# q and k projected channels first: rotation partners by two ScalarE copies, turned rotation tables kept on chip

### What does this kernel compute?

```python
h = concat([cls_tok, cls_token, patchify(x) @ W_lin.T + b_lin], axis=1)   # (64, 198, 192)
n = layernorm(h)
q, k, v = split(n @ w_qkv.T, 3)                # each to (64, 12 heads, 198, 16)
rot(t) = t * cos + stack([-t_odd, t_even]) * sin                # rotary, per token and channel pair
a = softmax(rot(q * 16**-0.5) @ rot(k).T)
h = h + (a @ v) @ w_proj.T + b_proj
n = layernorm(h)
up, gate = split(bitlinear(n, w_in, g_in), 2)  # rms norm, 8-bit rounding of activations, ternary weights
h = h + bitlinear(silu(gate) * up, w_out, g_out)
```

### What was edited?

q and k are projected with the weights as the stationary operand and the normalised tile as the moving one: six products of 128 columns in place of two of 384, and the result has channels on partitions and tokens along the row. The weight columns are reordered on chip once, so that the two channels of a rotation pair stand 64 partitions apart. ScalarE copies the result three times: once as it is (128 partitions), and twice by halves of 64 partitions into the other half of a new tile qks, which is then the partner of each channel. GpSimd multiplies by cosine and sine tables that have been spread, transposed and stored on chip at the start, and adds the products straight into qkd. The transposes of q and k, their copy, and the tables' share of each tile's DMA load are gone; the placing DMA is issued in two halves.

```diff
-TABS = 6
-TAB = D + 2 * DH
+TABS = 5
+TAB = D
+WRAP = TOKENS + TILE
+HALF = 64
...
-        qkp = sb("qkp", [128, 2, QK])
         qkd = sb("qkd", [128, 2, GROUPS, TILE])
+        turned = sb("turned", [128, 2, WRAP])
...
+        raw_qk = yg[0:DC, :, 0:QK]
+        angles = u[0:TT, 0, 0:4 * DH].rearrange("p (w t e) -> p w t e", w=2, t=2)
+        spread = junk[0:TT, :].rearrange("p (w t n) -> p w t n", w=2, t=2)
...
-                sp.wait_ge(qkT_copied, i + 1)
+                sp.wait_ge(rope_done, i + 1)
...
-                    sp.dma_start(qkT[0:128:2, :, place:place + n],
-                                 qkd[:, i % 2, :, lo:lo + n]).then_inc(qk_placed[i % 2], 16)
+                    for a in range(2):
+                        sp.dma_start(qkT[2 * a:128:4, :, place:place + n],
+                                     qkd[HALF * a:HALF * a + HALF, i % 2, :, lo:lo + n]).then_inc(qk_placed[i % 2], 16)
...
+            def turn_tables():
+                pe.wait_ge(loaded_attn, ATTN_LOADS)
+                pe.wait_ge(angles_spread, 8)
+                k = take("tables", 1, tables_ready, 2)
+                for w in range(2):
+                    for t in range(2):
+                        last = pe.transpose(turn[:, k, (2 * w + t) * TT:(2 * w + t + 1) * TT], spread[:, w, t, :], ident[0:TT, 0:TT])
+                last.then_inc(tables_turned, 1)
+
             def project_qk(i):
+                if i == 0:
+                    pe.wait_ge(qk_weights, 6)
                 pe.wait_ge(xT_copied, i + 1)
-                k = take(("qk", i), 1, qk_copied, i + 1)
-                for c in range(2):
-                    last = pe.matmul(turn[:, k, 0:QK], xT[:, i % 2, c, :], wqkv[:, c, 0:QK],
-                                     start=(c == 0), stop=(c == 1))
+                k = take(("qk", i), 1, qk_copied, COPIES * (i + 1))
+                for g in range(GROUPS):
+                    for c in range(2):
+                        last = pe.matmul(turn[:, k, g * TILE:(g + 1) * TILE], wqkv[:, c, g * 128:(g + 1) * 128], xT[:, i % 2, c, :],
+                                         start=(c == 0), stop=(c == 1))
                 last.then_inc(qk_ready, 1)
-
-            def transpose_qk(i):
-                pe.wait_ge(rope_done, i + 1)
-                k = take(("qkT", i), 1, qkT_copied, i + 1)
-                for c in range(GROUPS):
-                    last = pe.transpose(turn[:, k, c * TILE:(c + 1) * TILE], qkp[:, i % 2, c * 128:(c + 1) * 128],
-                                        ident[:, :])
-                last.then_inc(qkT_ready, 1)
...
-                for i in tile_at(s - 4):
-                    transpose_qk(i)
...
-            def copy_qkT(i):
-                act.wait_ge(qkT_ready, i + 1)
-                if i >= 2:
-                    act.wait_ge(qk_placed[i % 2], qk_count(i - 2))
-                act.activation(qkd[:, i % 2, :, :], turn[:, bank_of["qkT", i], 0:QK].rearrange("p (g n) -> p g n", g=GROUPS),
-                               ACT.Copy).then_inc(qkT_copied, 1)
+                for a in range(2):
+                    own, other = slice(HALF * a, HALF * a + HALF), slice(HALF * (1 - a), HALF * (1 - a) + HALF)
+                    act.activation(qks[own, i % 2, :], turn[other, bank_of["qk", i], 0:QK], ACT.Copy).then_inc(qk_copied, 1)
+
+            def permute_weights():
+                act.wait_ge(raw_loaded, 16)
+                for c in range(2):
+                    for g in range(GROUPS):
+                        act.activation(wqkv[:, c, g * 128:(g + 1) * 128].rearrange("p (a d h) -> p a d h", a=2, h=2),
+                                       raw_qk[:, c, :].rearrange("p (h g d a) -> p g a d h", h=2, g=GROUPS, a=2)[:, g, :, :, :],
+                                       ACT.Copy).then_inc(qk_weights, 1)
+
+            def copy_tables():
+                act.wait_ge(tables_turned, 1)
+                two = turn[:, bank_of["tables"], 0:2 * TOKENS].rearrange("p (w n) -> p w n", w=2)
+                act.activation(turned[:, :, 0:TOKENS], two, ACT.Copy).then_inc(tables_ready, 1)
+                act.activation(turned[:, :, TOKENS:WRAP], two[:, :, 0:TILE], ACT.Copy).then_inc(tables_ready, 1)
...
+            permute_weights()
...
-                for i in tile_at(s - 3):
-                    copy_qkT(i)
...
+            def spread_angles():
+                pool.wait_ge(angles_loaded, 32)
+                for w in range(2):
+                    for t in range(2):
+                        for a in range(2):
+                            pool.tensor_copy(spread[:, w, t, HALF * a:HALF * a + HALF].rearrange("p (r f h) -> p r f h", r=4, h=2),
+                                             angles[:, w, t, a:DH:2].unsqueeze(1).unsqueeze(3).broadcast_to([TT, 4, DH // 2, 2]))\
+                                .then_inc(angles_spread, 1)
+
             def rotate(i):
-                pool.wait_ge(qk_copied, i + 1)
-                pool.wait_ge(tab_loaded[i % TABS], tab_count(i))
+                if i == 0:
+                    pool.wait_ge(tables_ready, 2)
+                at = TILE * i % TOKENS
+                cos, sin = (turned[:, w, at:at + TILE].unsqueeze(1).broadcast_to([128, GROUPS, TILE]) for w in range(2))
+                pool.wait_ge(qk_copied, COPIES * i + 1)
                 if i >= 1:
                     pool.wait_ge(rope_done, i)
-                shape = [128, 2 * HEADS, DH // 2, 2]
-                cos, sin = (tab[:, i % TABS, D + k * DH:D + (k + 1) * DH].rearrange("p (e f) -> p e f", f=2).unsqueeze(1).broadcast_to(shape)
-                            for k in range(2))
-                src = qk[:, i % 2, :].rearrange("p (h e f) -> p h e f", e=DH // 2, f=2)
-                pool.tensor_tensor(ropec[:, :].rearrange("p (h e f) -> p h e f", e=DH // 2, f=2), src, cos, ALU.mult)\
-                    .then_inc(rope_parts, 1)
-                pool.tensor_tensor(ropes[:, :].rearrange("p (h e f) -> p h e f", e=DH // 2, f=2), src[:, :, :, ::-1],
-                                   sin, ALU.mult).then_inc(rope_parts, 1)
+                pool.tensor_tensor(ropec[:, :].rearrange("p (g n) -> p g n", g=GROUPS),
+                                   qk[:, i % 2, :].rearrange("p (g n) -> p g n", g=GROUPS), cos, ALU.mult).then_inc(rope_parts, 1)
+                pool.wait_ge(qk_copied, COPIES * i + 3)
+                pool.tensor_tensor(ropes[:, :].rearrange("p (g n) -> p g n", g=GROUPS),
+                                   qks[:, i % 2, :].rearrange("p (g n) -> p g n", g=GROUPS), sin, ALU.mult).then_inc(rope_parts, 1)
                 pool.wait_ge(rope_parts, 2 * i + 2)
                 if i >= 2:
-                    pool.wait_ge(qkT_ready, i - 1)
-                pool.tensor_tensor(qkp[:, i % 2, :].rearrange("p (c d h) -> p h c d", c=GROUPS, h=2),
-                                   *(r[:, :].rearrange("p (h c d) -> p h c d", c=GROUPS, h=2) for r in (ropec, ropes)),
-                                   ALU.add).then_inc(rope_done, 1)
+                    pool.wait_ge(qk_placed[i % 2], qk_count(i - 2))
+                pool.tensor_tensor(qkd[:, i % 2, :, :].rearrange("p g n -> p (g n)"), ropec[:, :], ropes[:, :], ALU.add)\
+                    .then_inc(rope_done, 1)
```

More of the change, by code:

```diff
@@ L131, in qk_count @@
 def qk_count(i):
-    return sum(16 * len(pieces(TILE * n, TILE, QRING)) for n in range(i % 2, i + 1, 2))
+    return sum(2 * 16 * len(pieces(TILE * n, TILE, QRING)) for n in range(i % 2, i + 1, 2))
 def beyond(i):
@@ L163, in tab_count @@
 def tab_count(i):
-    return 16 * (i // TABS + 1) + (16 * (3 * len(token_runs(0)) - 1) if i % TABS == 0 else 0)
+    return 16 * (i // TABS + 1) + (16 * (len(token_runs(0)) - 1) if i % TABS == 0 else 0)
 def build(nc, ins, out):
@@ L205, in build @@
         qk = sb("qk", [128, 2, QK])
+        qks = sb("qks", [128, 2, QK])
         ropec = sb("ropec", [128, QK])
         ropes = sb("ropes", [128, QK])
-        qkp = sb("qkp", [128, 2, QK])
         qkd = sb("qkd", [128, 2, GROUPS, TILE])
+        turned = sb("turned", [128, 2, WRAP])
         qkT = sb("qkT", [128, 2 * GROUPS, QRING])
@@ L291, in build @@
         qk_ready = sem("qk_ready")
+        angles_loaded = sem("angles_loaded")
+        raw_loaded = sem("raw_loaded")
+        qk_weights = sem("qk_weights")
+        angles_spread = sem("angles_spread")
+        tables_turned = sem("tables_turned")
+        tables_ready = sem("tables_ready")
         qk_copied = sem("qk_copied")
@@ L295, in build @@
         qkT_cleared = sem("qkT_cleared")
-        qkT_ready = sem("qkT_ready")
-        qkT_copied = sem("qkT_copied")
         qk_placed = [sem(f"qk_placed{p}") for p in range(2)]
@@ L348, in build @@
         ATTN_LOADS = 16 * 6
+        COPIES = 3
         FFN_LOADS = 16 * 6
@@ L373, in load_tab @@
                 if i >= TABS:
-                    sp.wait_ge(rope_done, i - TABS + 1)
+                    sp.wait_ge(h_ready, i - TABS + 1)
                 at = TILE * i % TOKENS
@@ L380, in load_tab_parts @@
```

(16 more changed lines are left out.)

### What does the profiler show before the change?

How to read it: one execution, slowest core, us unless ns; L and a number is a source line. 1 busy time by engine, 2 the same in 40 slices (tenths; PEclk the granted TensorE clock), 3 DMA queues, 4 the chain that set the end, 5 groups by cost and what they waited for, 6 DMA issues and landing times.

```text
span 1211.0 us, 36796 instructions
## 1 busy us (share of the span) xinstructions
PE 1167.1 (96%) x12229; PEld 833.6 (69%) x12229; DVE 960.5 (79%) x2335; ACT 870.5 (72%) x1736; POOL 892.4 (74%) x1605
## 2 busy tenths in 40 slices
PE   7789999999999999999999999999999999999887
PEld 6566776776776776776776776776776766766556
DVE  3455787888888888888788888888888878888886
ACT  1235678777777777777777777777777787777786
POOL 3855688877777787777787777877777787776454
PEclk9999999999999999999999999999999999999999
DMA  8434443443434344344434433344343443322110
GB/s 223 128 92 112 110 116 94 119 122 93 117 97 122 109 124 111 100 130 113 124 89 118 119 103 108 93 127 117 109 120 94 123 123 108 92 81 66 42 50 30
DMA packets 203607, 129.18 MB, mean 107 GB/s; under 512 B 57115, under 2 KB 202720, under 8 KB 203328
## 3 DMA queue, kind: packets, MB, share of 16 engines
q1 hardware_dynamic: 201384, 125.25, 37.7%
q10 hardware_dynamic: 2040, 1.60, 0.5%
HBM read 66.57 MB, written 10.70 MB: 64 GB/s over the span
## 4 chain that ended last, share of the span: by engine, by line
PE 89%; DVE 4%; ACT 2%; DMA 1%; issue 1%; POOL 1%; SPq 0%; POOLq 0%; ACTq 0%; DVEq 0%
PE turn L556 17%; PE score L614 13%; PE turn L636 11%; PE turn L574 11%; PE turn L665 7%; PE score L594 6%; PE turn L623 5%; PE turn L644 4%; PE turn L582 3%; DVE nmax L947 2%; PE turn L683 2%; PE turn L645 2%; PE turn L566 2%; PE turn L673 2%; PE turn L538 2%
## 5 line engine op out<-in xcount | busy, mean ns | idle before, releaser
L947 DVE TENSOR_REDUCE nmax<-score 99x8 f32<-99x1584 f32 x192 | 347.3, 1809 | 161.8 <-PE score L594 161.7
L765 ACT ACTIVATE prob<-score 99x1584 f32<-99x1584 f32 x192 | 286.6, 1493 | 89.5 <-PE score L614 89.1
L556 PE MATMUL turn<-wlin,xp 128*128 128x192 f32 x1188 | 226.3, 342 | 7.9 <-DMA xp<-in_x 7.9
L556 PEld LDWEIGHTS turn<-wlin,xp 128*128 128x128 f32 x1188 | 197.2, 195 | 17.8 <-issue 8.5
L614 PE MATMUL score<-qkT 32*99 32x198 f32 x3072 | 178.7, 347 | 7.7 <-DVE nmax L947 7.7
L636 PE MATMUL turn<-prob,vaug 99*32 99x198 f32 x3072 | 167.5, 337 | 0.0
L1134 POOL TENSOR_TENSOR yg<-early,gout 128x512 f32<-128x512 f32 x99 | 125.9, 1271 | 38.0 <-ACT yr L829 32.7
L574 PE MATMUL turn<-wqkv,xT 96*128 96x384 f32 x396 | 151.9, 506 | 0.0
L614 PEld LDWEIGHTS score<-qkT 32*99 32x99 f32 x3072 | 115.9, 160 | 50.2 <-issue 41.2
L788 ACT ACTIVATE xiT<-turn 96x256 bf16<-96x256 bf16 x99 | 37.6, 380 | 124.0 <-PE turn L654 123.8
L636 PEld LDWEIGHTS turn<-prob,vaug 99*32 99x32 f32 x3072 | 80.7, 109 | 63.1 <-issue 36.7
(11 more groups left out here) (94 smaller groups left out, 2401.4 us busy)
## 6 DMA issues: line engine op xcount, KB each, us to landing
xp<-in_x SPq DMA_DIRECT2D x63, 588.0 KB, 4.7
qkT<-qkd SPq DMA_DIRECT2D x84, 192.0 KB, 2.4
tab<-joined SPq DMA_DIRECT2D x98, 112.0 KB, 2.4
orec<-rden_kept SPq DMA_DIRECT2D x192, 49.5 KB
out<-h SPq DMA_DIRECT2D x99, 96.0 KB, 2.3
onum<-osb SPq DMA_DIRECT2D x64, 99.0 KB, 2.6
vaug<-vt SPq DMA_DIRECT2D x30, 148.5 KB
onum<-osb SPq DMA_DIRECT2D x64, 49.5 KB, 2.1
```

Of the source, the lines that this page charges most:

```text
L556: last = pe.matmul(turn[:, k, 0:D], xp[:, c, place:place + TILE], wlin[:, c, :], start=(c == 0), stop=(c == KC - 1))
L765: act.activation(prob[:, :, 4 * g:4 * g + 4, :].rearrange("p t r n -> p r t n"), score[0:TT, :, 0:2 * TOKENS].rearrange("p r (t n) -> p r ...
L947: dve.tensor_reduce(nmax[:, b % 2, :, g:HEADS:GROUPS].rearrange("p t r -> p r t"), score[0:TT, :, 0:2 * TOKENS].rearrange("p r (t n) -> p ...
```

### How fast was the old version?

| | before |
| --- | --- |
| time, median of 3 (range) | 1213.88 us (1212.98 to 1213.99) |
| the profiled execution, its time and span | 1212.84 us, 1211.0 us |
| PE (matmul) busy | 1167.1 us, 96% |
| PEld (weight load) busy | 833.6 us, 69% |
| DVE busy | 960.5 us, 79% |
| ACT busy | 870.5 us, 72% |
| POOL busy | 892.4 us, 74% |
| share of PE in the chain that ended last | 89% |

### Did it help?

Run time went up by 0.82%.

The changed kernel takes 1226.82 us (median of 20 executions, 1213.96 to 1233.44) against 1213.86 us (median of 20, 1212.46 to 1216.35). The ratio is 1.0082, 95% interval 1.0063 to 1.0102: slower. The profiled execution took 1220.52 us.

What follows compares the result with a forecast made beforehand. TensorE, busy 96% of the span, was taken as the bound. From 1213.9 us, 5 us for the transposes after the exponential's wait and 1 us at the start came off: about 1208 us, range 1197 to 1222 us, 8 times in 10.

Steps and rivals of the forecast that it cites:

- 42 us of transposes off TensorE: On TensorE, after the q and k projection: removing the transposes takes off 0.42 us in each of 99 steps, 42 us.
- The wait for the exponential lets only 0.05 of the 0.42 us through: Ahead of the maximum's scores on TensorE: earliest start 912.50 against 912.55 us, so about 5 of 42 us come through.
- Twelve narrow passes cost the 1.4 us of four wide ones: TensorE's q and k projection: twelve passes of 128 columns replace four of 384, same columns, priced at 1.4 us again.
- The rival that I had named: TensorE's narrow passes cost 0.19 us each, 2.29 us for twelve; about 1250 us, 1230 if partly hidden; slower over 0.2%: 0.23.
- ScalarE's extra copy goes into idle time, off the path: ScalarE's q and k copies: two of 0.48 us replace one, 48 us more in all, within 0.6 us idle before the gate.
- 1 us gained at the start: Kernel start: four fewer small table loads and one fewer PSUM trip, against turning weights and tables; estimated 1 us gained.
- GpSimd: GpSimd's three operations were forecast to keep their size.

### Why was the prediction wrong?

The forecast was 1208 us, faster, by this sum: 42 us of transposes off TensorE, of which the wait for the exponential keeps all but 5, and 1 us at the start. (By the forecast's own terms, 42 - 0.37 x 97, it would be 6 and not 5.) Measured was 1226.82 us, slower by 0.8% (0.6 to 1.0%).

**The main cause.** Two things make the 13 us between the medians. First, the change gave ScalarE one copy more per tile, and TensorE now waits for ScalarE: of the 0.27 us a step that the change frees on TensorE (the transposes' 0.42 less 0.15 that the narrow passes cost more), the wait for the exponential takes back 0.19 and the wait for the bank of q and k 0.16, which is more than all of it. In full flow the step grew from 11.34 to 11.42 us, 6.1 us from the 31st to the 191st of the 192 row maxima. With one ScalarE copy fewer (the exchange of the rotation partners left out) and nothing else different, the step was 11.27 us and the span 1198.5 us at a full clock, against 1212.1 us for the changed kernel. Second, the granted clock. TensorE's mean clock is 0.979 to 1.000 in the changed kernel, median 0.985, and 0.993 to 0.997 in nearly all executions of the one before; the span of the changed kernel is 1212.1 us at 1.000 and 1225.0 us at 0.985. Near equal clocks, 1214.9 us at 0.997 and 1216.0 at 0.994 stand against 1209.1 and 1210.8 to 1211.3 us, some 5 us: that is the pipeline's part. The other 8 us of the 13 go with the clock; why it falls is open, as said below.

**"The wait for the exponential lets only 0.05 of the 0.42 us through": right.** The time from the start of the q and k products to the maximum's scores went from 1.793 to 1.709 us, 0.08 less. With the exponential cut from 1.49 to 1.16 us, and one copy fewer, it was 1.523 us and the step 11.06: the saving is there, 0.27 us, and the wait for the exponential holds back about 0.2 of it.

**"Twelve narrow passes cost the 1.4 us of four wide ones": near.** They take 1.53 us where no wait follows, against 1.37 for the wide ones ahead of the transposes. The narrow form itself accounts for 0.05 of that: in the first steps, where no scores follow, it is 1.34 against 1.29 us. The rest, 0.1 us against the kernel before, lies where TensorE turns from the products to the scores, as far as these rows tell. So 0.27 us a step was to be had and not 0.42. The rival that I had named, passes at the embedding's 0.19 us each and 1250 us in all, did not happen: 1.53 / 12 = 0.13 us each.

**"ScalarE's extra copy goes into idle time, off the path": this is the step that failed.** I priced two half copies at 0.48 us each in place of one of 0.48 and looked at ScalarE's 0.6 us of idle time ahead of the tanh. In the kernel before, that stretch is:

```profile
900.75 0.49 ACT L745 ACTIVATE qk<-turn 128x384 f32<-128x384 f32 x1
901.14 0.48 ACT L751 ACTIVATE qkd<-turn 128x384 f32<-128x384 f32 x1
901.51 0.63 ACT L803 ACTIVATE junk<-early 128x512 f32<-128x512 f32 x1
...
903.22 0.69 ACT L796 ACTIVATE early<-turn,fxh 128x512 f32<-128x512 f32 x1 [0.60 <-PE turn L665]
```

From the first copy to the next operation ScalarE needs 1.54 us instead of 0.75, 0.79 more, which is above that idle time. And the idle time was not the only thing in reach: the three copies hold the PSUM bank of q and k for 1.5 us, and when the feed-forward products are to write to that bank, TensorE waits for the last copy, 34 times and 11.7 us in all. That puts 0.16 us on the step, in the value group ahead of the feed-forward products, twice the 0.08 that came through. It is the time of holding that matters, and not how often the bank is shared: by the order in which the kernels hand out their banks, the feed-forward products take the bank of q and k in about 33 of 76 steps of full flow after the change and in 67 before it, and with the one copy of 0.49 us they never waited for it.

When the half copies read SBUF and the bank came free after the first copy, the wait went (0.809 us again, 1205.7 us at a full clock), but the tanh came later still, VectorE freed its bank later, and the output and value projections' slots grew by 0.10 us together: the step was 11.36 us. When the exponential was shortened in that kernel the step stayed at 11.36 us, since the wait ahead of the value projection grew by 0.19. Only taking a copy off ScalarE removed both.

The Trainium skill has the general rule ("Perfetto Trace Analysis", Identifying Performance Opportunities): a gap that repeats on the engine that should be saturated can mean that there are not enough buffers in SBUF or PSUM for the next tile. The traces agree in that the gap repeats, 34 times, and ends when a bank comes free; the four banks are as many as before, and what grew is the time for which one is held, 0.5 to 1.5 us.

**The clock was not in the sum: 8 of the 13 us of slowdown.** Of the 19 us between forecast and measurement, the pipeline makes 11 (5 slower at equal clocks where 6 faster was forecast) and the clock 8. I took the full clock in the middle for the clock of the whole. The kernel before had lost some at the start already (0.95 over the first 100 us); the changed one had 0.90 there. It differs from one profiled execution to the next: with the bank freed early the first 100 us had 1.00, with one filler transpose 0.88. What such a stretch costs shows at the 31st row maximum: it stood at 206.4 us in the changed kernel, and at 200.0 us in the one with the bank freed early, though the first maximum of both came at 37.6 us; the freed bank may have a small share in that. The Trainium skill ("TensorE: Matmul & The Clock Gate", What's actually happening) says that the default state of the array's clock is the throttled one and that activity releases it. The traces agree in so far as the clock falls only where TensorE pauses, while its many short gaps in the middle, 26 of 980 us, left it at 1.00.

That taking the transposes away is what tips the start and the end is likely but not shown. The kernel before, that kernel with a shorter exponential, and the changed one with three transposes per step put back have 36 of 39 recorded executions at 0.992 to 0.997. The changed kernel and its other variants have 34 of 58 below 0.992, with one transpose put back (0.985 to 0.993) as with one ScalarE copy fewer (0.983 to 1.000), so the waits for ScalarE's third copy are not what lowers the clock. Which pause decides, and why it differs from one execution to the next, stays open.

**"1 us gained at the start": right in sign, and lost again.** The first row maximum came at 37.6 us instead of 39.5; by the 31st both were at 206.4 us, in the execution whose clock was 0.90 there.

**GpSimd** did its part a little faster, 0.93 instead of 1.00 us for each of the two products with the tables, and nothing came of it.

### What carries over to other kernels?

In a pipeline where one engine is 96% busy, ask of every operation that a change moves to another engine: which bank does it hold, which loop does it sit in (here products, exponential, scores), and what stands behind it in that engine's order? Idle time of that engine ahead of one operation is not room if the operation in front holds a buffer that the busy engine wants next. And where time differs between executions of one kernel, set each against its granted clock before explaining a median.

### What did the runs show of the hardware?

Copies by ScalarE from PSUM of 128 x 384 that start on the same partitions overlap: 0.49 us each, but 0.38 us from start to start. Half copies of 64 x 384 from the other half's partitions do not: 0.49 us each and 0.50 us from start to start, and the whole copy in front of them isn't overlapped either (608.16 to 608.67). Halving the partitions saved nothing, and from start to start a half copy took 0.12 us more than a whole one. With the half copies reading SBUF instead of PSUM it was the same, 0.54 us from start to start. The smaller size is not the reason: in the same traces ScalarE's operations on 12, 96, 99 and 128 partitions, which all start at the first partition, are overlapped by about 0.1 us by what stands behind them when nothing has to be waited for, the 12 partitions of `copy_maxT` like the 128 of `copy_v`. Only around the half copies, one of which reads and the other of which writes from partition 64 on, does the next operation start 0.02 us after the end.

The Trainium skill ("Perfetto Trace Analysis", Optimizing Scalar/DVE Operations) says that the profile shows about twice the fixed data-access overhead of a ScalarE operation, since the half that is the write acknowledgement overlaps with the next instruction; the whole copies agree in that they overlap, by 0.11 us, the half copies don't. For VectorE the skill ("VectorE: DVE Perf Modes", Two Vector instructions with no wait between them) has a rule that an instruction whose operand starts in another group of 32 partitions than the one before is held until that one has finished; these ScalarE rows look alike, but no run here separates a start on other partitions than the operation before from a copy whose input and output start on different ones.

TensorE's idle time in short gaps, 2.7% of the 980 us in the middle of the changed kernel, left the clock at 1.00 there, and so it was in all nine profiled executions. A step with three filler transposes (0.37 us from the first to the q and k products) cost 0.28 us over the changed kernel, 11.70 against 11.42 us, though TensorE had 0.17 us of wait in that very place, and one filler transpose cost 0.06 us: work put ahead of a producer was not free here, where the copies behind it were late already.
